# Stack parts moved straight between on-chip buffers, the first residual ahead of statistics, and router logits and top two at the start of a step

### What is the reference?

```python
mod = (silu(c) @ wmod).reshape(8, 6, 1, 128)      # sa, ca, ga, sb, cb, gb
h = layernorm(x) * (1 + ca) + sa
# attention: q, k, v = h @ w + b; each block of 128 queries sees itself and its
# neighbours, |key - query| <= 128; softmax of q.k / sqrt(8); then @ wo + bo
x = x + ga * attention(h)
h = layernorm(x) * (1 + cb) + sb
logits = h @ gate                                  # 8 experts
weights, selected = top_k(logits, 2); weights = softmax(weights)
# expert e: (silu(h @ w1[e]) * (h @ w3[e])) @ w2[e]
x = x + gb * sum_over_selected(weight * expert(h))
```

### What does the change do?

The DRAM tensor `stack_d` goes away. A batch's parts go by 18 transfers from `parts` into the slots of `qs` and `kd`: 6 for q, and 12 for k (one for each of the two heads of a pair). `parts` has two buffers. For the first three batches the moves are issued in the step that makes the parts, later ones at the beginning of the next step. At the start VectorE makes the residual of batch 0 ahead of batch 1's layer norm statistics. The router logits of a batch move on TensorE from slot 6 or 7 of a step to slot 0, where the transposes of `xn` now follow the first scores B; VectorE copies the logits in slot 0 and takes the top two in slot 2, both formerly in slot 7.

```diff
-            def store_part(b, part):
+            def move_part(b, part):
+
+                r = b % RING
                 sp.wait_ge(s[("part_cast", "part1_cast", "part2_ready")[part]], b + 1)
-                for side, of in enumerate((QP, KP)):
-                    for slot in range(NSLOT):
-                        if of[slot] == part:
-                            sp.dma_start(stack_d[b, side, :, slot], parts[:, side, part, :]).then_inc(s["parts_stored"], 16)
-
-            def fill_stacks(b):
-                sp.wait_ge(s["parts_stored"], NSTORES * 16 * (b + 1))
-                if b == 0:
+                if part == 0 and b == 0:
                     sp.wait_ge(s["stack_const0"], 1)
...
-                q_src, k_src = (stack_d[b, side].rearrange("c s p t -> (c s) (p t)") for side in range(2))
-                sp.dma_start(qs[0:SROWS, r].rearrange("r p t -> r (p t)"), q_src).then_inc(stack_in[r], 16)
-                for h in range(H2):
-                    rows = slice(h * HROWS, (h + 1) * HROWS)
-                    sp.dma_start(kd[rows, r, h].rearrange("r p t -> r (p t)"), k_src[rows]).then_inc(stack_in[r], 16)
+                for slot in range(NSLOT):
+                    if QP[slot] == part:
+                        sp.dma_start(qs[16 * slot:16 * slot + 16, r], parts[:, b % 2, 0, part, :]).then_inc(stack_in[r], 16)
+                    if KP[slot] == part:
+                        for h in range(H2):
+                            lo = 16 * slot + D * h
+                            sp.dma_start(kd[lo:lo + D, r, h], parts[64 * h:64 * h + 64, b % 2, 1, part, :]).then_inc(stack_in[r], 16)
+
+            def move_parts(b):
+                for part in range(3):
+                    move_part(b, part)
...
+                if RING <= step + AHEAD - 1 < B:
+                    move_parts(step + AHEAD - 1)
+                if 0 <= step + AHEAD < RING:
+                    move_parts(step + AHEAD)
                 if 2 <= step < 2 + E // 2:
                     load_experts(2 * (step - 2))
-                if 0 <= step + AHEAD - 1 < B:
-                    fill_stacks(step + AHEAD - 1)
-                if 0 <= step + AHEAD < B:
-                    store_part(step + AHEAD, 0)
-                    store_part(step + AHEAD, 1)
-                if 0 <= step + AHEAD < B:
-                    store_part(step + AHEAD, 2)
...
@@ ScalarE, cast_part
-                if b >= 1:
-                    act.wait_ge(s["parts_stored"], NSTORES * 16 * b)
-                nc.scalar.copy(parts[:, :, 0, :], qkf[:]).then_inc(s["part_cast"], 1)
+                if b >= 2:
+                    act.wait_ge(stack_in[(b - 2) % RING], NMOVES * 16 * ((b - 2) // RING + 1))
+                nc.scalar.copy(parts[:, b % 2, :, 0, :], qkf[:]).then_inc(s["part_cast"], 1)
...
@@ VectorE, the steps
-                    if j == 7 and has(step - 4):
+                    if j == 0 and has(step - 4):
+                        logits_copy(step - 4)
+                    if j == 2 and has(step - 4):
                         top2(step - 4)
                     if j == 3 and has(step - 3):
                         ln2_stats(step - 3)
                     if j == 4 and step == -AHEAD:
                         residual(0)
                         part2_first(0)
+                        ln1_stats(1)
...
-                    if j == 1 and has(step + AHEAD + 1):
+                    if j == 1 and step > -AHEAD and has(step + AHEAD + 1):
                         ln1_stats(step + AHEAD + 1)
...
@@ TensorE, the steps
-                    if j == 7 and step > B and has(step - 4):
-                        logits(step - 4)
                     if has(a):
                         scores_A(a, j)
+                    if j == 0 and has(step - 4):
+                        logits(step - 4)
+                    if has(prev):
+                        scores_B(prev, j, 0)
                     if j == 0 and has(nxt):
                         xn_T(nxt)
-                    if has(prev):
-                        scores_B(prev, j, 0)
-                    if j == 6 and step <= B and has(step - 4):
-                        logits(step - 4)
```

More of the change, by code:

```diff
@@ L75, in sem @@
             return ctx.enter_context(nc.semaphore(name))
-        stack_d = nc.dram_tensor("stack_d", [B, 2, H2 * D, NSLOT, NPAIR, L], BF16, kind="Internal").ap()
         mod_d = nc.dram_tensor("mod_d", [B, 5 * P], F32, kind="Internal").ap()
@@ L136, in adaln_attention_moe @@
         qkf = sb("qkf", [P, 2, L])
-        parts = sb("parts", [P, 2, 3, L], BF16)
+        parts = sb("parts", [P, 2, 2, 3, L], BF16)
         resid = sb("resid", [P, 2, L])
@@ L240, in adaln_attention_moe @@
             "ln1_steps veps_ok rstd_ok stack_const0 stack_const1 vx_zero vx_ones "
-            "xn_ready xnT_ps hT_ready qk_ps qkf_ready part_cast part1_cast resid_ready part2_ready parts_stored v_ps v_ready "
+            "xn_ready xnT_ps hT_ready qk_ps qkf_ready part_cast part1_cast resid_ready part2_ready v_ps v_ready "
             "scoresA rowmax half_max mT_ps mT_ready emin_ready m_in0 m_in1 "
@@ L251, in adaln_attention_moe @@
         rounds = NTILE // TRING - 1
-        NLOADS = 3
-        NSTORES = 2 * NSLOT
+        NMOVES = (1 + H2) * NSLOT
         @block.sync
@@ L275, in _ @@
             sp.dma_start(gate_sb[:], gate).then_inc(s["wo_in"], 16)
-            def store_part(b, part):
+            def move_part(b, part):
+                r = b % RING
                 sp.wait_ge(s[("part_cast", "part1_cast", "part2_ready")[part]], b + 1)
-                for side, of in enumerate((QP, KP)):
-                    for slot in range(NSLOT):
-                        if of[slot] == part:
-                            sp.dma_start(stack_d[b, side, :, slot], parts[:, side, part, :]).then_inc(s["parts_stored"], 16)
-            def fill_stacks(b):
-                sp.wait_ge(s["parts_stored"], NSTORES * 16 * (b + 1))
-                if b == 0:
+                if part == 0 and b == 0:
                     sp.wait_ge(s["stack_const0"], 1)
-                elif b < RING:
+                elif part == 0 and b < RING:
                     sp.wait_ge(s["stack_const1"], b)
-                if b >= RING:
+                if part == 0 and b >= RING:
                     sp.wait_ge(s["scoresB"], 16 * (b - RING + 1))
-                r = b % RING
-                q_src, k_src = (stack_d[b, side].rearrange("c s p t -> (c s) (p t)") for side in range(2))
-                sp.dma_start(qs[0:SROWS, r].rearrange("r p t -> r (p t)"), q_src).then_inc(stack_in[r], 16)
-                for h in range(H2):
-                    rows = slice(h * HROWS, (h + 1) * HROWS)
-                    sp.dma_start(kd[rows, r, h].rearrange("r p t -> r (p t)"), k_src[rows]).then_inc(stack_in[r], 16)
+                for slot in range(NSLOT):
[8 more added lines that the diff above has]
+                    move_part(b, part)
             def load_experts(e):
@@ L392, in cast_part @@
                 act.wait_ge(s["qkf_ready"], 2 * b + 2)
-                if b >= 1:
-                    act.wait_ge(s["parts_stored"], NSTORES * 16 * b)
-                nc.scalar.copy(parts[:, :, 0, :], qkf[:]).then_inc(s["part_cast"], 1)
+                if b >= 2:
+                    act.wait_ge(stack_in[(b - 2) % RING], NMOVES * 16 * ((b - 2) // RING + 1))
+                nc.scalar.copy(parts[:, b % 2, :, 0, :], qkf[:]).then_inc(s["part_cast"], 1)
             def cast_part1(b):
                 act.wait_ge(s["resid_ready"], b + 1)
-                nc.scalar.copy(parts[:, :, 1, :], resid[:]).then_inc(s["part1_cast"], 1)
+                nc.scalar.copy(parts[:, b % 2, :, 1, :], resid[:]).then_inc(s["part1_cast"], 1)
             def m_copy(b, half):
@@ L587, in part2 @@
                 pool.wait_ge(s["part1_cast"], b + 1)
-                nc.gpsimd.tensor_tensor(parts[:, :, 2, :], resid[:], parts[:, :, 1, :], ALU.subtract).then_inc(s["part2_ready"], 1)
+                nc.gpsimd.tensor_tensor(parts[:, b % 2, :, 2, :], resid[:], parts[:, b % 2, :, 1, :], ALU.subtract).then_inc(s["part2_ready"], 1)
             def pad_term(b):
@@ L785, in residual @@
                     dve.wait_ge(s["part2_ready"], b)
-                nc.vector.tensor_tensor(resid[:], qkf[:], parts[:, :, 0, :], ALU.subtract).then_inc(s["resid_ready"], 1)
+                nc.vector.tensor_tensor(resid[:], qkf[:], parts[:, b % 2, :, 0, :], ALU.subtract).then_inc(s["resid_ready"], 1)
             def part2_first(b):
                 dve.wait_ge(s["part1_cast"], b + 1)
-                nc.vector.tensor_tensor(parts[:, :, 2, :], resid[:], parts[:, :, 1, :], ALU.subtract).then_inc(s["part2_ready"], 1)
+                nc.vector.tensor_tensor(parts[:, b % 2, :, 2, :], resid[:], parts[:, b % 2, :, 1, :], ALU.subtract).then_inc(s["part2_ready"], 1)
             def values(b):
@@ L887, in ln2_normalise, with logits_copy @@
                                             ALU.subtract, ALU.mult).then_inc(s["xn2_ready"], 1)
-            def top2(b):
```

(4 more changed lines are left out.)

### What does the profiler show before the change?

One profiled execution on the slowest core, in us unless ns is written; L12 is line 12 of the kernel. 1 busy time (PEld: TensorE's weight loads), 2 busy tenths in 40 slices (PEclk: granted clock), 3 DMA queues, 4 the chain that ended last, 5 costly groups with the idle time before them and its releaser, 6 DMA issues. The chain is left out here.

```text
span 367.1 us, 6860 instructions
## 1 busy us (share of the span) xinstructions
PE 283.7 (77%) x2281; PEld 205.9 (56%) x2281; DVE 227.9 (62%) x573; ACT 186.7 (51%) x406; POOL 180.4 (49%) x269
## 2 busy tenths in 40 slices
PE   3548899989998999998732549897999889899400
PEld 2124454555555565554331339897998889899400
DVE  5538778778888898883458944443444444354064
ACT  7322376757675766668400144554555545555150
POOL 3300226455655476467630254665666656665321
PEclk9999599999999999999965559999999999999955
DMA  3666443949393947200000011111111111112192
GB/s 90 176 157 154 106 104 88 266 127 292 86 293 85 272 108 174 53 16 3 16 14 15 0 33 26 38 43 46 36 45 45 36 46 36 45 39 42 33 247 86
DMA packets 38163, 33.18 MB, mean 90 GB/s; under 512 B 4473, under 2 KB 32137, under 8 KB 38129
## 3 DMA queue, kind: packets, MB, share of 16 engines
q1 hardware_dynamic: 35152, 27.17, 28.6%
q0 software_dynamic: 2496, 5.12, 5.4%
q10 hardware_dynamic: 480, 0.47, 0.4%
HBM read 21.71 MB, written 10.96 MB: 89 GB/s over the span
## 5 line engine op out<-in xcount | busy, mean ns | idle before, releaser
L813 DVE TENSOR_REDUCE negm<-psA 128x4 f32<-128x1024 f32 x64 | 78.1, 1223 | 19.1 <-PE psA L1134 18.1
L425 ACT ACTIVATE probs<-psB 128x512 f32<-128x512 f32 x128 | 71.2, 594 | 23.7 <-PE psB L1156 23.2
L694 POOL DMA_INDIRECT y_d<-kd,sca_idx x39 | 44.0, 1128 | 39.1 <-ACT kd L491 34.1
L583 POOL TENSOR_SCALAR_AFFINE_SELECT probs<-probs 128x512 f32<-128x512 f32 x64 | 39.2, 637 | 45.1 <-ACT probs L425 45.1
L1290 PE MATMUL psA<-kd,probs 128*128 128x128 f32 x416 | 53.7, 285 | 8.8 <-issue 6.1
L1290 PEld LDWEIGHTS psA<-kd,probs 128*128 128x128 f32 x416 | 50.4, 198 | 11.1 <-issue 8.0
L1131 PE MATMUL psA<-kd,qs 96*128 96x512 bf16 x128 | 49.4, 408 | 5.9 <-DMA kd<-stack_d 5.0
L1156 PE MATMUL psB<-qs,kd 98*128 98x256 bf16 x256 | 46.3, 278 | 1.8 <-ACT probs L425 1.3
L689 POOL DMA_INDIRECT kd<-h_d,gat_idx x39 | 38.3, 982 | 18.5 <-issue 7.0
L1300 PE MATMUL psM<-probs,kd 128*128 128x128 f32 x312 | 41.3, 275 | 0.4 <-ACT kd L491 0.4
L1023 DVE TENSOR_TENSOR kd<-psA,kd 128x512 f32<-128x512 f32 x26 | 18.0, 691 | 38.0 <-PE psA L1290 28.7
(11 more groups left out here) (185 smaller groups left out, 405.7 us busy)
## 6 DMA issues: line engine op xcount, KB each, us to landing
stack_d<-parts SPq DMA_DIRECT2D x96, 64.0 KB, 2.5
w_sb<-in_L_ffn_experts_w_dram SPq DMA_DIRECT2D x12, 512.0 KB, 5.9
qs<-stack_d SPq DMA_DIRECT2D x8, 384.0 KB, 6.3
kd<-stack_d SPq DMA_DIRECT2D x16, 192.0 KB, 6.5
mod_sb<-mod_d SPq DMA_DIRECT2D x8, 320.0 KB, 4.3
probs<-y_d SPq DMA_DIRECT2D x8, 256.0 KB, 4.9
h_d<-h SPq DMA_DIRECT2D x8, 128.0 KB, 2.0
out_dram<-probs SPq DMA_DIRECT2D x4, 256.0 KB, 2.3
```

The lines of the kernel that those rows point to most:

```text
L425: nc.scalar.activation(probs[:, kt, n % PRING], psB[:, kt, :].rearrange("p (h q) -> p h q", h=H2), ACT.Exp).then_inc(s["exped"], 1)
L583: nc.gpsimd.affine_select(out=u, in_=u, compare_op=ALU.is_ge, fill=0.0, base=0, pattern=[[0, 2 * H2], [-sign, P]], channel_multiplier=sign ...
L694: pool.indirect_dma_start(y_d, bass.IndirectOffsetOnAxis(ap=sca_idx[:, n:n + 1], axis=0), ys[:, r], None).then_inc(scattered[r], 16)
L813: nc.vector.tensor_reduce(negm[:, b % 2, :, :, j], psA[:, n % 2].rearrange("p q (h k) -> p q h k", h=H2), AX.X, ALU.max, negate=True).then ...
```

### How long did it take before?

| | before |
|---|---|
| median of 3 runs (lowest, highest) | 366.72 us (365.25, 367.69) |
| profiled execution: its time, its span | 368.86 us, 367.1 us |
| TensorE busy over the span | 283.7 us, 77% |
| VectorE, ScalarE, GpSimd busy | 62%, 51%, 49% |
| granted TensorE clock, mean | 0.913 of full speed |
| TensorE busy from 55 to 70 us, from 150 to 170 us | 14.30 of 15, 19.34 of 20 us |
| TensorE busy from 20 to 30 us, from 190 to 200 us | 5.09 of 10, 2.12 of 10 us |
| stores to `stack_d`: 96 of 64.0 KB, issue to landing | 2.5 us |
| loads of `qs` and `kd` from it: 8 of 384.0 KB, 16 of 192.0 KB | 6.3 us, 6.5 us |
| HBM read, written | 21.71 MB, 10.96 MB |

### Did it help?

The kernel now needs 1.1% more time.

| | before | after |
|---|---|---|
| median of 11 runs (lowest, highest) | 366.78 us (365.25, 369.97) | 371.25 us (369.63, 374.03) |
| ratio, 95% interval | | 1.011 (1.0077 to 1.0143) |
| profiled execution: its time, its span | 368.86 us, 367.1 us | 370.99 us, 369.2 us |
| HBM read, written | 21.71 MB, 10.96 MB | 15.41 MB, 4.67 MB |
| first scores begin | 26.14 us | 25.31 us |

The kernel became 1.1% slower. The last four lines of the table say where: until the last exponential the changed kernel is 1.53 us ahead, and at the first gather it is 3.16 us behind. The tail of the attention phase lost 4.7 us, and 1.1 us came back behind the first gather. (The profiled execution of the kernel before lies 2.1 us above its median, so the spans differ by less than the medians.)

The account below looks back on a forecast made before the run. The prediction took the start (TensorE waiting for the first stack) and the attention phase's serial tail to set the time. -5.0 us at the start and +3.5 us in the tail gave -1.5 us, so 365.2 us, range 361 to 369.

Parts of the forecast that it names:

- 5.0 us won at the start: Start: TensorE's 5.0 us of waiting for the stacks, 4.1 us of it once, nearly all taken away.
- I expect them landed when TensorE ends the value projection of batch 1: Start: batch 0's eighteen moves landed at 22.05 us, which takes away nearly all 5.0 us of TensorE's wait.
- The tail term: End of the attention phase, a serial chain through all engines: earlier top two and router logits together add 3.5 us.
- For the top two the forecast: Tail, VectorE's queue ahead of the second layer norm's statistics: 0.9 us added for batch 6, 1.74 us for batch 7.
- the logits ahead of the output projection: Tail: router logits standing ahead of the output projection cost 0.63 us, perhaps twice.
- Between the two stretches: Between the start and the attention phase's tail: TensorE nearly always busy, so little change expected.
- The strongest way to the other side: Moves write into few partitions and land late, tail pays in full: only 1 us won at the start, 369.2 us.

### Why was the prediction wrong?

The prediction was 365.2 us, a gain of 1.5 us as the sum of 5.0 us won at the start and 3.5 us lost in the tail. Measured were 371.25 against 366.78 us.

**Main cause of the slowdown.** The router logits and the top two moved to the beginning of a step, where they stand ahead of the chain that ends the attention phase. That part of the change alone took the kernel from 367.59 to 374.08 us (1.0172, 1.0134 to 1.021); the whole change with that part put back took 365.90 us (0.9952, 0.9932 to 0.9972). The stretch from the last exponential of the attention phase to the first gather for the experts was 34.25 us before, 38.94 after, 38.45 with that part alone and 34.70 with it put back. Ahead of that stretch, from the first scores to the last exponential, the changed kernel took 151.63 us and with that part put back 150.15 us; with the top two alone put back late it was 150.27 us. There the early top two delays row maxima on VectorE, and TensorE waits 2.0 us for them.

**The step that failed: "I expect them landed when TensorE ends the value projection of batch 1".** The prediction took the eighteen moves of batch 0, the direct transfers that fill its stack, as landed by 22.05 us and took away nearly all of TensorE's 5.0 us of waiting for stacks (4.1 and about 1.0). Only the second wait went. One queue issues a move in 0.66 us from start to start, so eighteen take 11.8 us, and the first scores began at 25.31 instead of 26.14 us: 0.8 us won there, with 5.5 us spent waiting. Moving six of the eighteen to ScalarE's queue brought the first scores to 22.97 us and left 0.61 us of wait, so in the changed kernel it was the issue that held them up; its last move landed 1.8 us after the end of its issue. Until the last exponential the gain came to 1.5 us, not 5.0. The trace of the kernel before had the number: its twelve stores of a batch, from the same kind of rows, took 7.66 us on the same queue, 0.64 each. By that price the prediction's own sum would have been 11.6 + 18 x 0.64 = 23.1 us for the last issue and, with the 2.5 us in which a store landed, 25.6 us for the first scores.

**The early residual won nothing that the start could use.** It brought the third part 2.4 us earlier (13.1 instead of 15.5 us), but the queue comes to that part's three moves only after fifteen others, at about 21.5 us. This is read from the trace; it had no run of its own.

**The tail term was right in kind and somewhat small: 3.5 us forecast, 4.7 us in the trace.** For the top two the forecast was 0.9 us for batch 6 and 1.74 us for batch 7; with the top two alone put back late, 0.91 and 1.65 us came back. For the logits ahead of the output projection the forecast was 0.63 us, perhaps twice; measured were 0.85 us for batch 6, where the projection also waits for VectorE's copy of the logits, and 0.4 us for batch 7. What the forecast lacked is the remaining 0.9 us, in which TensorE ran at a lower granted clock than in the kernel before: 0.5 us at batch 6's projection, in the changed kernel only, and 0.4 us ahead of batch 7's, which the kernel with the logits and top two put back shows too.

**Between the two stretches the prediction expected little.** Net it was little, 0.7 us won from the first scores to the last exponential, but as the difference of two larger things: with the logits and top two put back it was 2.2 us, of which 1.0 us is the second wait for a stack; the rest of the 2.2 us is not placed.

**The strongest way to the other side, as the prediction named it, was the one that happened, for another reason.** It had about 1 us won at the start and the tail paid in full, 369.2 us, because moves into few partitions land late; in the changed kernel they were issued late. Measured was 2 us more. The profiled executions account for 2.1 us of slowdown: 1.5 us won until the last exponential, 4.7 us lost in the tail, 1.1 us won back behind the first gather. The medians differ by 4.5 us, since the profiled execution of before took 2.1 us longer than its median; which stretch is shorter in the median run no trace shows.

**The saved traffic showed little in the time.** HBM reads fell from 21.71 to 15.41 MB and writes from 10.96 to 4.67 MB, but in the middle of the attention phase (90 to 110 us) TensorE was busy 19.31 of 20 us before and 18.82 after.

### What carries over to other kernels?

Cost a row of small transfers by how many one queue must issue, and take the price of one from the trace; removing a trip through DRAM shortens nothing if the number of issues goes up and they are what is waited for.

Moving side work to the beginning of a step cost little here while TensorE set the pace (the early top two made the stretch from the first scores to the last exponential 1.4 us longer, over all steps), and nearly its full length in the last steps (1.65 us of a 1.74 us group for one batch), where the same queue carries the chain that all wait for. Check the last two steps by themselves, and there leave side work behind the chain, where it runs in other engines' time.

A resource that passes from one use to the next, as this kernel's `psM`, turns a new order into new waits: list who takes it in turn before moving one of them.

### What did the runs show of the hardware?

The price of issuing a move hardly depended on its size: of the moves up to 40 us in the changed kernel the 64.0 KB ones took 0.58 us in the median and the 32.0 KB ones 0.62 us. Two of the earlier loads of 192.0 KB, in rows of 4 KB, had taken 0.89 us together. The Trainium skill, page "DMA: Bandwidth & Descriptors", section "Issuing engines are not separate DMA queues", says that starting transfers on several engines only saves the time to initiate them, "which is usually small relative to the DMA itself". By this trace initiating was not small: eighteen initiations made 11.8 us, and the last transfer landed 1.8 us later. With six of them on ScalarE's queue 2.3 us was saved at the first scores, less than the 4.0 us that six take on one queue (6 x 0.66): the scores then began 3.2 us after the last issue.

TensorE's granted clock fell earlier in the changed kernel's tail. From 175 to 185 us it was at full level throughout before; after, the windows (engine busy times and counts, then the clock, the DMA share and GB/s) read:

```profile
175.00:180.00 5.00, 4.02 (x36) 2.45 (x32) 0.17 (x1) 2.42 (x6) 3.05 (x7) 0.87 0.10 30
180.00:185.00 5.00, 3.57 (x36) 1.61 (x36) 3.44 (x20) 0.59 (x1) 1.61 (x3) 0.78 0.00 0
```

The projection at 178.74 us took 1.22 us there, as at the lower of the two levels (1.2 instead of 2.4 GHz), against 0.71 us in the kernel before and in the kernel with the top two late. It is a loss of 0.5 us that the changed kernel's trace has and the others do not. Why the clock fell earlier there is not shown.
